# Axial attention on one core: the first turn and shift of maxima moved ahead of a projection, and the turn done in bfloat16

### What does this kernel compute?

```python
def _axial_attn(x, ln_g, ln_b, Wq, Wkv, Wg, bg, Wo, bo):
    xn = (x - mu) * jax.lax.rsqrt(var + LN_EPS) * ln_g + ln_b
    xf = xn.reshape(b * h, w, d)
    q = xf @ Wq
    k, v = jnp.split(xf @ Wkv, 2, axis=-1)
    q, k, v = (split_heads(q) * SCALE, split_heads(k), split_heads(v))
    dots = jnp.einsum('bhid,bhjd->bhij', q, k)
    attn = jax.nn.softmax(dots, axis=-1)
    out = jnp.einsum('bhij,bhjd->bhid', attn, v)
    gates = jax.nn.sigmoid(xf @ Wg + bg)
    out = out * gates @ Wo + bo
    return out.reshape(b, h, w, d)

x = x + _axial_attn(_gn(x), ln_g, ln_b, Wq, Wkv, Wg, bg, Wo, bo)   # _gn: group norm, 32 groups
```

### What does the change do?

Three edits. In the prologue, turn and shift of pair 0 now follow the projection of v directly, with two filler products between them; the projection of q and k of rows 4 to 7 comes after. The turned maxima and the identity they are multiplied with are bfloat16 instead of float32r. The identity for the turn is made on GpSimd instead of being cast from the float32 one on VectorE, and the row of maxima is zeroed by a memset.

```diff
-        row_max = sb("row_max", [P, QUADS, DIM_HEAD], F32R)
-        turn_ident = sb("turn_ident", [P, P], F32R)
+        row_max = sb("row_max", [P, QUADS, DIM_HEAD], BF16)
+        turn_ident = sb("turn_ident", [P, P], BF16)
...
+            nc.gpsimd.memset(turn_ident[:], 0.0)
...
+            nc.gpsimd.affine_select(out=turn_ident[:], in_=turn_ident[:], compare_op=ALU.not_equal, fill=1.0,
+                                    base=0, pattern=[[-1, P]], channel_multiplier=1)
...
+            nc.vector.memset(row_max[:], 0.0).then_inc(ones_ready, 1)
+            nc.vector.memset(col_scale[:, 5], 1e-30).then_inc(wscale_tmp, 1)
+
+
             dve.wait_ge(sum_cols_rdy, 1)
-            nc.vector.tensor_copy(row_max[:], sum_cols[:, 0:QUADS]).then_inc(ones_ready, 1)
-            nc.vector.memset(col_scale[:, 5], 1e-30).then_inc(wscale_tmp, 1)
-
-
-            dve.wait_ge(ones_ready, 1)
...
             dve.wait_ge(ident_ready, 1)
-            nc.vector.tensor_copy(turn_ident[:], ident[:])
...
             project_v(0, 1, work_b)
+            transpose_max(0)
+            warm_up(2)
+            pe.wait_ge(consts_ready, 2)
+            shift(0)
             qk_bank = strip_qk_banks[1]
             pe.wait_ge(xt_hi_rdy, 2)
             upper_heads(0, 0, 1, qk_bank[0])
-            transpose_max(0)
             pe.wait_ge(v_rdy, 1)
             upper_heads(1, 0, 1, qk_bank[1])
-            pe.wait_ge(consts_ready, 2)
-            shift(0)
```

### What does the profiler show before the change?

How to read it: one execution, slowest core, us unless ns; L and a number is a source line. 1 busy time by engine, 2 the same in 40 slices (tenths; PEclk the granted TensorE clock), 3 DMA queues, 4 the chain that set the end, 5 groups by cost and what they waited for, 6 DMA issues and landing times.

```text
span 296.8 us, 10757 instructions
## 1 busy us (share of the span) xinstructions
PE 272.7 (92%) x4224; PEld 226.8 (76%) x4224; DVE 239.1 (81%) x528; ACT 192.2 (65%) x288; POOL 200.4 (68%) x195
## 2 busy tenths in 40 slices
PE   2596697689999999999999999999999999999995
PEld 2485476568887888888888888888888888788884
DVE  1398774857888898999899989998999877777885
ACT  0201336686878787888788878887888878775320
POOL 8103374999897979797979898989888766360000
PEclk9997999999999999999999999999999999999999
DMA  5980000008566666767676767676767676767001
GB/s 150 300 213 0 3 0 2 2 2 188 120 160 163 160 164 148 171 146 173 144 175 141 177 141 177 140 178 140 178 139 180 141 180 141 173 145 179 27 20 55
DMA packets 34601, 38.84 MB, mean 131 GB/s; under 512 B 4880, under 2 KB 21904, under 8 KB 34576
## 3 DMA queue, kind: packets, MB, share of 16 engines
q1 hardware_dynamic: 33168, 37.77, 53.7%
q10 hardware_dynamic: 1408, 0.72, 0.9%
HBM read 4.92 MB, written 4.19 MB: 31 GB/s over the span
## 4 chain that ended last, share of the span: by engine, by line
PE 76%; DVE 7%; ACT 5%; DMA 5%; SPq 4%; issue 3%; POOL 0%; ACTq 0%; DVEq 0%
PE work_b L927 14%; PE work_a L927 13%; PE sum_ps L1023 9%; PE score_ps L993 9%; PE sum_ps L1050 8%; PE attn_ps L1038 7%; DMA x_sb<-in_x 4%; SPq L280 3%; PE score_ps L1009 3%; PE work_a L914 2%; PE score_ps L886 2%; ACT probs L497 2%; PE score_ps L983 2%; PE work_a L877 2%; DVE qk_part L803 1%
## 5 line engine op out<-in xcount | busy, mean ns | idle before, releaser
L394 POOL TENSOR_TENSOR qk_part<-qk,qk_part 128x512 f16<-128x512 f32 x56 | 64.1, 1166 | 30.1 <-ACT qk_part L472 29.4
L711 DVE TRANSPOSE_TENSOR_REDUCE row_max<-score_ps 128x32 fp32r<-128x1024 f32 x64 | 76.2, 1228 | 6.9 <-PE score_ps L983 5.0
L497 ACT ACTIVATE probs<-score_ps,exp_scale 128x1024 f32<-128x1024 f32 x64 | 67.9, 1116 | 15.7 <-PE score_ps L1009 15.7
L1023 PE MATMUL sum_ps<-probs,sum_cols 128*32 128x128 f32 x992 | 33.5, 276 | 0.0
L1038 PE MATMUL attn_ps<-probs,v_sb 128*32 128x128 f32 x992 | 32.8, 273 | 0.0
L1050 PE MATMUL sum_ps<-wo_sb,og 128*128 128x128 f32 x240 | 32.8, 279 | 0.0
L472 ACT CAST qk_part<-qk 128x512 f16<-128x512 f32 x56 | 32.4, 638 | 0.0
L993 PE MATMUL score_ps<-stack 128*128 128x128 f16 x448 | 30.1, 220 | 0.8 <-DMA stack<-qk_part 0.4
L993 PEld LDWEIGHTS score_ps<-stack 128*128 128x128 f16 x448 | 25.1, 98 | 6.7 <-issue 4.8
L1050 PEld LDWEIGHTS sum_ps<-wo_sb,og 128*128 128x128 f32 x240 | 29.2, 192 | 0.3 <-issue 0.2
L468 ACT COPY qk<-work_b 128x512 f32<-128x512 f32 x28 | 16.4, 587 | 19.2 <-PE work_b L927 19.2
(11 more groups left out here) (160 smaller groups left out, 627.9 us busy)
## 6 DMA issues: line engine op xcount, KB each, us to landing
stack<-qk_part SPq DMA_DIRECT2D x224, 128.0 KB, 2.4
out<-y_sb SPq DMA_DIRECT2D x31, 128.0 KB, 2.0
x_sb<-in_x SPq DMA_DIRECT2D x7, 512.0 KB, 8.2
x_sb<-in_x SPq DMA_DIRECT2D x2, 256.0 KB, 5.8
w_sb<-in_L_conv_Wkv ACTq DMA_DIRECT2D x1, 256.0 KB, 7.6
w_sb<-in_L_conv_Wq ACTq DMA_DIRECT2D x1, 128.0 KB, 6.6
w_sb<-in_L_conv_Wg ACTq DMA_DIRECT2D x1, 128.0 KB, 7.1
wo_sb<-in_L_conv_Wo ACTq DMA_DIRECT2D x1, 128.0 KB, 6.9
```

Source lines behind the costliest of these rows:

```text
L394: nc.gpsimd.tensor_tensor(qk_part[:, b, 2 * j + 1, g], qk[:, g, j], qk_part[:, b, 2 * j, g], ALU.subtract).then_inc(qk_lo, 1)
L497: nc.scalar.activation(probs[:, pb, HALVES[half]], score_ps[:, HALVES[half]], ACT.Exp, scale=exp_scale[:, 1:2]).then_inc(probs_sb, 1)
L711: nc.vector.tensor_reduce(row_max[:, quads, 0:SUM_BLOCKS], score_ps[:, quads].rearrange("p r k (c t) -> p r (k c) t", c=SUB), AX.X, ALU.ma ...
L1023: done = nc.tensor.matmul(to[q, :], sum_cols[:, k], probs[:, pb, r, k], start=k == 0, stop=k == HEAD_ROWS - 1)
```

### How fast was the old version?

| | before |
|---|---|
| time, median of 3 runs | 300.02 us (299.53 to 300.54) |
| the profiled execution's own time | 298.52 us |
| its span | 296.8 us |
| TensorE matmul (PE) busy | 272.7 us, 92% |
| TensorE weight load (PEld) busy | 226.8 us, 76% |
| VectorE (DVE) busy | 239.1 us, 81% |
| ScalarE (ACT) busy | 192.2 us, 65% |
| GpSimd (POOL) busy | 200.4 us, 68% |
| granted TensorE clock, mean | 0.992 |
| share of the chain of waits: PE, DVE, ACT | 76%, 7%, 5% |

### Faster or slower?

Faster: a run takes 0.78% less time than it did.

| | before | after |
|---|---|---|
| first measurement, median | 299.91 us (4 runs) | 297.52 us (4 runs, 296.98 to 297.78) |
| ratio, 95% interval | | 0.9922 (0.9907 to 0.9937) |
| measured again, median | 298.80 us (17 runs) | 297.51 us (12 runs) |
| ratio, 95% interval | | 0.9956 (0.9938 to 0.9975) |
| the profiled execution: time, span | 298.52, 296.8 us | 297.31, 295.6 us |

The change makes the kernel faster, by 1.3 us (second measurement) to 2.4 us (first). The two intervals just miss each other; the kernel before varies by more than 2 us from run to run, and the first measurement has only four runs of it. Two runs are far off and don't enter the ratios: 659 us of the kernel before and 306 us of the one with doubled bfloat16 turns.

What follows compares the result with a forecast made beforehand. The prediction took the prologue's chain of waits and, in steady steps, TensorE alone as the bound. Its terms 1.45 + 0.15 + 1.8 = 3.4 us led from 300.0 to 296.6 us, 8 times in 10 within 295.0 to 298.3.

Steps and rivals of the forecast that it cites:

- The move: Prologue: turn and shift of pair 0 ahead of the projection bring the maxima of pair 1 about 1.45 us earlier.
- It carries to the end: After the prologue: later work hangs on pair 1's maxima and TensorE, so the 1.45 us gain lasts to the end.
- The dropped cast: VectorE's list ahead of the group norm's scale: dropping the 0.22 us cast saves 0.15 us.
- The bfloat16 turn: Steady steps on TensorE: 0.14 us against 0.057 for 16-bit; 0.06 us saved in each of 31 turns, 1.8 together.
- The way to slower: VectorE: 64 transposing maxima of 1.23 us take twice as long into bfloat16, kernel about 320 us; chance of slower 0.04.

### Why the time came out within the range, and which term failed

I predicted 296.6 us within 295.0 to 298.3, and the kernel takes 297.5. The change had three parts: turn and shift of the first pair of rows moved ahead of a projection in the prologue, the turn of the maxima done in bfloat16, and one cast dropped from VectorE's list. The main cause of the gain is the move ahead in the prologue: with the move alone, types as before, the kernel took 298.13 us against 299.37, and the whole change took 297.51 against 298.80. Of the 3.4 us that I forecast, the 1.8 for the bfloat16 turn, more than half, did not come. That the time still lies inside the range is in part luck. Without that term my sum gives 298.4 us, just outside; it started from a median of 300.0 us, and the same kernel before took 299.4 and 298.8 us when it was measured again.

The sum had three terms.

**The move, 1.45 us: right.** Turn and shift of pair 0 need only maxima that are ready by 45.8 us, but stood behind a projection. Moved ahead of it, the exponential, VectorE's parts of q and k and the maxima of pair 1 come earlier by 1.70 us in the traces, of which 0.25 were there before the moved lines: 1.45. Some 0.1 of these come from the turn's new type: with the move alone, counted from the same point, the exponential started 1.35 us earlier.

**It carries to the end: right only in part.** The lead fell from 1.70 us at the sixth turn to 1.47 at the seventh, where TensorE waited 0.54 us for the copies of q and k into their stacks, and was 1.2 us of span at the end. The chain of waits runs there through SyncE, which issues 15 of these copies back to back. In the kernel before no product waited for them at this place; in a second profiled execution of the changed kernel the wait was 0.28 us, with the move alone 0.24, and with the turns doubled 0.69 (float32r) and 2.10 us (bfloat16). The medians of many runs average over it.

**The dropped cast, 0.15 us: a little too large.** From the end of the group norm's statistics the changed kernel had gained 0.03 us by the first transposition of normalized tokens, and with the new types alone the first turn came 0.13 us earlier, counted from the same point. Filler products of TensorE stand beside the cast on the chain at that place, 1.74 us of them in the kernel before and 1.81 in the changed one. That they take up what the shorter list of VectorE frees fits these numbers, but no run parts it.

**The bfloat16 turn, 0.06 us in each of 31 turns or 1.8 us: wrong, nearly all of it is nothing.** I read the 0.14 us from the start of the turn to that of the next product as the turn's cost and compared it with 0.057 us for a 16-bit product. But the next product writes a bank out of which ScalarE is still copying; the copy ended at 150.93 us and the product began at 150.98. With the new types alone the kernel took 298.85 us against 299.37, a ratio of 0.9991 with an interval of 0.9969 to 1.0013. With every turn done twice, in either type, a step of four rows stayed at 14.91 us. With ScalarE copying only half of each bank the product followed the turn after 0.03 to 0.04 us, and the kernel took 294.18 us. I took TensorE's near 100% busy share for a proof that every product is on its path; a turn put into a wait fills it, and looks busy.

What failed is the place on the path rather than the price. Where no copy holds up what follows, the float32r turn is the dearer one, by an amount of the size that I had assumed: filler products behind the last turn start 0.17 us after it in float32r and 0.06 in bfloat16, and doing it twice adds 0.11 us there in float32r and 0.06 in bfloat16. After the moved first turn the difference is 0.09 us up to the exponential (1.67 against 1.58 us). But among the thirty-two turns of the changed kernel only the first and the last two have fillers behind them. What the type would bring at the others with the wait gone was not run.

What bfloat16 halves is the weight load, as the traces of before and after show (ns, min/median/max):

```profile
L1000 PEld LDWEIGHTS sum_ps<-turn_ident,row_max x32: 186/187/192, 47.1 to 284.7; 128*128 128x128 f32 x32
```

```profile
L1001 PEld LDWEIGHTS sum_ps<-turn_ident,row_max x32: 94/96/98, 45.6 to 283.6; 128*128 128x128 bf16 x32
```

The Trainium skill, page "TensorE: Matmul & The Clock Gate", section "Weight-path perf modes — Fast Weight Load (FWL) and DoubleRow", says that a full load of 128 columns in a type other than float32 is made in parallel chunks, measured about twice as fast. The 96 ns of bfloat16 against 187 agree with that if float32r counts as float32, which its 187 ns suggest.

**The way to slower, a transposing maximum twice as long into bfloat16, did not come:** 1228 ns on the mean of 64, before and after.

### What carries over to other kernels?

A row on a fully busy engine is on the path only if what follows starts when it ends. Before pricing a cheaper instruction, look up what the *next* one on its engine waits for, here the end of another engine's copy out of the bank it writes, and whether the gap would stay. The same instruction can be free in most of its places and cost its price in a few. In a prologue, walk the chain for a product that stands ahead of something ready earlier: such a move is worth its full distance, as far as transfers that are barely on time let it through.

### What did the runs show of the hardware that I had not expected?

- What follows a float32r product of 128 columns depends on when its weights were loaded. In the kernel with doubled float32r turns, a turn at 150.22 us whose load had started at 150.06 was followed by its double after 0.06 us, as in bfloat16; one whose load started with it, at 45.96 us, only after 0.17. The product behind the double came after 0.11 us both times. In bfloat16 the double came after 0.06 to 0.07 us in either place.
- The granted clock in the prologue differs between executions of nearly the same work: from 28 to 31 us it was 0.81 and 0.86 in the kernels before and after, and 0.50 in the kernel with the move alone and in a second profiled execution of the changed kernel. In the latter the first turn came at 46.04 us instead of 45.59. Such a shift is a third of what the change gives, so single traces must be compared from a common point on.
- One late copy of q and k into their stacks can cost more than the change. TensorE's waits for them in the kernel with doubled bfloat16 turns (us in total, times, longest):

```profile
PE score_ps L994 <- DMA stack<-qk_part: 2.5, 2, 2.1
```

Its profiled execution took 300.58 us, its median 297.88. The loss was larger than the wait: the lead over the kernel before was 1.38 us at the sixth turn and -2.01 at the seventh, 3.4 us less, 2.1 of them the wait. TensorE, idle for most of the two microseconds before, was then granted the lower clock (1.2 GHz) for a while, as the windows around it show (us, busy us of PE, PEld, DVE, ACT, POOL, granted clock, DMA share, GB/s):

```profile
94.00:96.00 2.00, 0.44 (x8) 0.44 (x9) 0.01 (x1) 1.28 (x3) 1.16 (x2) 1.00 0.33 98
96.00:98.00 2.00, 2.00 (x20) 2.00 (x18) 1.78 (x2) 0.59 (x1) 2.00 (x2) 0.66 0.59 132
98.00:100.00 2.00, 2.00 (x12) 2.00 (x11) 1.19 (x2) 0.19 (x1) 1.92 (x3) 0.50 0.93 216
```

With the wait of 0.54 us in the changed kernel the granted clock stayed at 1.00 from 92 to 102 us. The late copy stood behind one issue of 2.03 us on SyncE, and 3.67 us passed on the chain from its issue to the product that waited, against 1.87 and 2.44 us in the changed kernel. What makes them long stays open.
